# Adaptive attention and routed FFN on 32 x 64 tokens: third pair's masked scores ahead of gated z, bias behind the b_lo work, last regrouping over two queues, first m's operands in pieces

## Chip, cores and metric

The kernel runs on one core of a Trainium2 chip, in one launch. The metric is the device time of a run in microseconds. The page and the trace come from one profiled execution of the same program.

## What is computed

The input x has 32 rows of 64 tokens x 1024 features in float32. Two residual blocks follow each other, each with a conditioned map in front (cut from the reference):

```python
# block 1: a 64x64 matrix per row, mixed from 8 kernels by a small conditioned MLP
att = softmax(gelu(gelu(emb @ W0 + b0) @ W1 + b1) @ W2 + b2)
y   = einsum('boi,bih->boh', att @ weight, x) + (att @ bias_k)[:, :, None]
Q, K, V = y * q_sign, y * k_sign, y * v_sign            # per head, 4 heads of 256 features
scores = einsum('bthd,bshd->bhts', Q, K) * scale
attn   = where(causal, sigmoid(scores * 4), 0)
x = x + einsum('bhts,bshd->bthd', attn, V)
# block 2: a grouped convolution of 9 taps over the features, then a routed low-rank map
c = conv1d(x, weight, groups=4) + (cond @ c_weight.T)[:, :, None] + bias
gate = softmax over the 16 largest of c @ Wq.T @ keys.T, 0 for the others (64 experts)
z = (c @ A.T) * gate (8 columns an expert)
x = x + z @ B.T * 2
```

## The kernel before

Two rows (128 tokens) form a pair; there are 16 pairs. Each pair passes three stages, and `run(eng, step)` calls `step(a, c, f)` on every engine with the pair in stage a (conditioned map and attention), the pair behind it in stage c (convolution) and the one behind that in f (router and FFN). The first four steps are written out, a hardware loop (`Fori`) runs the middle ones, and the last two are written out again. In each step an engine works down its own list in order, and engines wait for each other on semaphores. The step that is_first(f) selects has the third pair in a, the second in c and the first in f.

Products that need precision split both operands in a rounded part (`_hi`, float32r) and the remainder (`_lo`) and sum three products. So A (`a_raw`, 528 columns by 8 quarters of features, loaded in PIECES = 4 pieces), B (`b_raw`, 4 pieces), x, c, the mixed scores m and the gated z all have a high and a low tile. ACT makes the high ones (`a_high`, `b_high`, `m_out`, `zt_high`, `conv_high`); DVE or POOL subtract for the low ones (`a_low`, `b_low`, `m_low`, `zt_low`, `x_low`, `conv_low`).

The order of work that the change touches:

- Stage a: PE `y_product` (L1206, weights wt_sb), DVE `y_out` (L880), POOL `bind_k` (L517), PE `scores` (L1224), ACT `scores_tanh` (L695), DVE `masked` (L958 attnT; L965 cprod and L974 cvec, which carry the bias), PE `m_product` (L1235, weights wn_sb), ACT `m_out` (L704) and DVE `m_low` (L1006), PE `attn_x` (L1250), DVE `attn_out` (L1036) and `residual` (L1048). For the first pair DVE makes m_hi of its second row itself (L1000).
- Stage c: `regroup` copies x1 through 16-partition pieces into xg, eight transfers a pair, all on SP's queue (L364) but for the first pair's second row and three of the second pair's, which ACT issues (L630, L672). PE `conv` (L1267), DVE `conv_out` (L991), ACT `conv_high`, POOL `conv_low` (L548).
- Stage f: PE `z_product` (L1335 to L1344) with the router's two small products inside it, ACT `query_out` and `router_exp` (L688), DVE `router` (L914 to L949: top 16, gate, then zg), PE `turn`, then `out_product` (`out_first` for the first pair, L1307 to L1317, where b_lo is still being made), DVE `final` (L1060).
- The weights of the first pairs don't come from memory: DVE and ACT put them into wt_sb[0] and wn_sb[0] (`pair_weights`, L843, and L602), and DMAs take those of the second and third pair out of agg_sb (L395, L766, L768, L625). The third pair's x is loaded into wk0's place (`x_third_load`).
- ps_y is written by y_product of the pair after the one whose attn_x it holds, so y_product waits for attn_out (r_rdy), half a pair at a time (L1199).

Of the kernel before, what the change touches and what calls it, by code (L numbers as in the profile page):

```python
# [38 lines left out]
Q = 8  # L39
# [37 lines left out]
def adaln_attn_ffn_kernel(nc, x, pack_0, pack_p, pack_k, pack_m, pair_w, toep, a_t, b_t, out):  # L77
    ctx = ExitStack()
    with ctx:
# [158 lines left out]
        m_rdy = sem("m_rdy")  # L238
        mlo_rdy = sem("mlo_rdy")
        xhi_rdy = sem("xhi_rdy")  # L240
        xlo_rdy = sem("xlo_rdy")
# [77 lines left out]
        def _(sp):  # L319
# [36 lines left out]
            def regroup(pair):  # L356

                n, par = number(pair), pair[1]
                wait(sp, x1_rdy, n * 2 + 2)
                wait(sp, c_mm, n * 2)  # L360
                for j in range(1 if is_first(pair) else 2):
                    for g in range(1 if is_second(pair) and j else G):
                        lo = j * S + g * GC
                        sp.dma_start(xg[:, j, g, 0:M + 1],  # L364
                                     x1_sb[par][lo:lo + GC, :, 0:M + 1]).then_inc(xg_in[j * G + g], 16)
# [94 lines left out]
        def _(pool):  # L460
# [69 lines left out]

            def a_low(i):

                qs = slice(i * Q // PIECES, (i + 1) * Q // PIECES)
                pool.wait_ge(a_hi_rdy, i + 1)
                nc.gpsimd.tensor_tensor(a_lo[:, qs], a_raw[:, qs], a_hi[:, qs].bitcast(F32),
                                        ALU.subtract).then_inc(a_lo_pool, 1)
# [15 lines left out]
            def step(a, c, f):  # L552
                if a is not None and not is_third(a):
                    bind_k(a)
                if is_first(a):
                    x_round(1)
                    x_rest_second()
                if is_second(a):
                    pool.wait_ge(c_step, 3)
                    a_low(0)  # L560
                    bind_k((1, 0))
                if is_first(f):
                    pool.wait_ge(c_step, 5)
                if a is not None and not is_first(a) and not is_second(a):
                    x_low(a)
                if is_first(f):
                    pool.wait_ge(b_lo_rdy, PIECES)
                if c is not None and not is_first(c):
                    conv_low(c)
# [5 lines left out]
        def _(act):  # L575
# [30 lines left out]
            act.dma_start(toep_sb[:], toep).then_inc(toep_in, 16)  # L606
            for i in range(1, PIECES):
                a_load(i)
# [57 lines left out]
            def regroup_rest(pair):  # L666

                act.wait_ge(x1_rdy, 4)
                act.wait_ge(c_mm, 2)
                for g in range(1, G):  # L670
                    lo = S + g * GC
                    act.dma_start(xg[:, 1, g, 0:M + 1],  # L672
                                  x1_sb[pair[1]][lo:lo + GC, :, 0:M + 1]).then_inc(xg_in[G + g], 16)
# [57 lines left out]
            def step(a, c, f):  # L731
# [7 lines left out]
                if f is not None:  # L739
                    query_out(f)  # L740
                if is_first(f):
                    regroup_rest(c)
# [4 lines left out]
                if a is not None:  # L747
                    scores_tanh(a)
                if is_first(a):
                    x_third_load()  # L750
                    agg_out(0, 0)
                if is_first(c):
# [9 lines left out]
                if is_first(a):  # L762
                    agg_out(0, 1)
                    act.wait_ge(zeros, 1)
                    act.wait_ge(agg_rdy[0], 2)
                    act.dma_start(wt_sb[1][0:S, 0:S], agg_sb[0][2:P:B, :]).then_inc(wt_in[1], 16)  # L766
                    for j in range(2):
                        act.dma_start(wt_sb[0][j * S:(j + 1) * S, j * S:(j + 1) * S],  # L768
                                      agg_sb[0][4 + j:P:B, :]).then_inc(wt_in[0], 16)
                    agg_out(1, 0)  # L770
                    agg_out(1, 1)
# [19 lines left out]
        def _(dve):  # L791
# [41 lines left out]
            def pair_weights(form, dst, done):  # L833


                nc.vector.scalar_tensor_tensor(out=wk_prod[form], in0=wk0[:, form], scalar=cinv[:],
                                               in1=ps_c[1][:, 0:NK].unsqueeze(1).to_broadcast([P, S, NK]),
                                               op0=ALU.mult, op1=ALU.mult).then_inc(wk_step, 1)
                dve.wait_ge(wk_step, form + 1)
                nc.vector.reduce_sum(wkc[:, form], wk_prod[form], AX.X).then_inc(wkc_rdy, 1)  # L840
                dve.wait_ge(wkc_rdy, form + 1)
                for lo in ((0,), (0, S))[form]:
                    nc.vector.tensor_copy(dst[0][lo:lo + S, lo:lo + S], wkc[lo:lo + S, form]).then_inc(done, 1)  # L843

# [15 lines left out]
            def a_low(i):  # L860
                qs = slice(i * Q // PIECES, (i + 1) * Q // PIECES)
                dve.wait_ge(a_hi_rdy, i + 1)
# [43 lines left out]
            def router(f):  # L906
# [30 lines left out]
                                        ALU.mult, ALU.mult).then_inc(gate_rdy, 1)  # L937

                wait(dve, gate_rdy, n + 1)
                wait(dve, t_mm, n)  # L940
# [10 lines left out]
            def masked(pair):  # L951

                n = number(pair)
                if is_first(pair):
# [4 lines left out]
                                               in1=mask_st[:].unsqueeze(1).to_broadcast([P, H, S]),  # L959
                                               op0=ALU.add, op1=ALU.mult).then_inc(attn_rdy, 1)  # L960
                if is_first(pair):
                    bias_mask(pair, 0)
# [33 lines left out]
            def m_low(pair):  # L996
# [6 lines left out]
                wait(dve, ax_mm, n * 2)  # L1003
                for j in range(2):
                    rows = slice(j * S, (j + 1) * S)
                    nc.vector.tensor_tensor(m_lo[rows, :, rows], ps_s[rows, 0:H * S]  # L1006
                                            .rearrange("p (h t) -> p h t", h=H),
                                            m_hi[rows, :, rows].bitcast(F32), ALU.subtract).then_inc(mlo_rdy, 1)

# [54 lines left out]
            def step(a, c, f):  # L1064
# [18 lines left out]
                if f is not None:  # L1083
                    router(f)
                if is_last(f):
                    final((f[0], 0), 1)
                if a is not None:
                    masked(a)
# [14 lines left out]
                if is_first(f):  # L1103
                    b_low(0)
                    b_low(1)
                if is_first(a):
                    dve.wait_ge(vb_in, 16)
                if a is not None:
                    attn_out(a, range(2))
                if is_first(f):  # L1110
                    b_low(2)
                    b_low(3)
                if a is not None:
                    attn_out(a, range(2, H))
                if f is not None:
# [12 lines left out]
        def _(pe):  # L1128
# [109 lines left out]
            def attn_x(pair):  # L1238
# [6 lines left out]
                for h, i in ((0, 0), (0, 1), (2, 0), (2, 1), (0, 2), (1, 0), (1, 1), (1, 2),  # L1245
                             (2, 2), (3, 0), (3, 1), (3, 2)):
                    if (h, i) == (0, 2):
                        wait(pe, mlo_rdy, n * 2 + 2)
# [153 lines left out]
            def step(a, c, f):  # L1402
# [6 lines left out]
                elif f is not None:  # L1409
                    if is_second(f):  # L1410
                        pe.wait_ge(a_lo_pool, 1)
                        pe.wait_ge(a_lo_rdy, PIECES - 1)
# [109 lines left out]
```

## Time and profile before

| | us |
|---|---|
| runs of the kernel before, median (lowest to highest) | 353.46 (353.09 to 353.98), 3 runs |
| the profiled execution | 353.48 |
| its span, first to last instruction | 351.6 |
| busy: PE / DVE / POOL / ACT | 345.4 / 229.7 / 110.9 / 84.4 |

PE's granted clock is at its full level in every slice of the span. The page sets out busy time by engine (part 1), the span in slices (part 2), the chain that ended last (part 4) and groups of instructions by line (part 5). The timeline lists instructions by start, with the idle time in front of them and what ended it in square brackets. PE is matmuls, PEld the weight loads ahead of them, ACTq and SPq the issuing of DMAs.

### The profile page before, as it was taken

The page shows a single profiled execution, that of the slowest core. Times are in us where ns is not written, and L with a number is a line of the kernel's source. Part 1 is how long each engine was busy: PE and PEld are TensorE (multiplying, and loading weights), DVE is VectorE, ACT ScalarE, POOL GpSimd, SP SyncE. Part 2 cuts the span into 40 slices and gives each one's busy share as a digit, 9 for nine tenths or more (in the row PEclk, how much of TensorE's full clock was granted, in tenths as well). Part 3 has the DMA queues.
Part 4 walks back from the last instruction along what each step waited for, and adds up shares of the span by engine and source line. Part 5 has one row for each costly group of instructions (what it writes and reads, how often), then busy time and mean ns, then how long its engine had stood idle before and what let it go on. Part 6 is the DMA issues. An engine that isn't in the chain of part 4 may idle for free.

```text
span 351.6 us, 8063 instructions
## 1 busy us (share of the span) xinstructions
PE 345.4 (98%) x2811; PEld 320.4 (91%) x2811; DVE 229.7 (65%) x635; ACT 84.4 (24%) x169; POOL 110.9 (32%) x84
## 2 busy tenths in 40 slices
PE   7999999999999999999999999999999999999996
PEld 6789889999899999989899998989999898999895
DVE  5878997847565674756568475655847565583543
ACT  5325460402213040221304022130402213030210
POOL 4345027132242413224241322424132242411110
PEclk9999999999999999999999999999999999999999
DMA  6968545324242433414252251424225142502202
GB/s 222 363 181 251 115 152 118 87 82 88 95 77 86 103 82 88 107 58 84 79 111 78 85 111 60 82 74 111 83 86 110 55 87 76 106 5 80 42 30 91
DMA packets 41319, 35.87 MB, mean 102 GB/s; under 512 B 16400, under 2 KB 33368, under 8 KB 41304
## 3 DMA queue, kind: packets, MB, share of 16 engines
q1 hardware_dynamic: 38516, 29.82, 33.4%
q10 hardware_dynamic: 2788, 5.85, 5.0%
q8 instruction: 9, 0.15, 0.2%
q14 instruction: 6, 0.05, 0.1%
HBM read 17.65 MB, written 9.46 MB: 77 GB/s over the span
## 4 chain that ended last, share of the span: by engine, by line
PE 90%; DVE 5%; SPq 1%; DMA 1%; issue 1%; ACT 1%; POOL 0%; ACTq 0%; DVEq 0%; POOLq 0%
PE ps_c L1267 16%; PE ps_y L1206 8%; PE ps_z L1335 7%; PE ps_z L1392 7%; PE ps_z L1391 7%; PE ps_z L1396 7%; PE ps_z L1344 7%; PE ps_z L1336 7%; PE ps_y L1250 6%; PE ps_s L1224 4%; PE ps_s L1235 2%; PE ps_t L1352 2%; SPq L364 1%; DMA xg<-x_sb 1%; DVE a_lo L863 1%
## 5 line engine op out<-in xcount | busy, mean ns | idle before, releaser
L548 POOL TENSOR_TENSOR c_lo<-c_sb,c_hi 128x1024 fp32r<-128x1024 f32 x15 | 36.0, 2399 | 126.6 <-ACT c_hi L729 120.0
L1267 PE MATMUL ps_c<-toep_sb,xg 128*128 128x128 f32 x512 | 64.4, 278 | 0.4 <-DMA xg<-x_sb 0.4
L1267 PEld LDWEIGHTS ps_c<-toep_sb,xg 128*128 128x128 f32 x512 | 59.9, 191 | 1.7 <-DMA xg<-x_sb 0.5
L1335 PE MATMUL ps_z<-a_hi,c_hi 128*128 128x264 f32 x224 | 60.0, 300 | 0.0
L517 POOL TENSOR_TENSOR kT<-yT,qk 128x512 f32<-128x512 f32 (+1 forms) x32 | 32.2, 1027 | 79.0 <-DVE yT L880 79.0
L1336 PE MATMUL ps_z<-a_lo,c_hi 128*128 128x264 f32 x224 | 56.6, 283 | 0.0
L1060 DVE TENSOR_TENSOR o_sb<-ps_z,x_sb 128x512 f32<-128x512 f32 x30 | 20.7, 691 | 49.2 <-PE ps_z L1396 49.2
L1391 PE MATMUL ps_z<-b_hi,zt_hi 128*128 128x512 f32 x112 | 43.7, 390 | 0.0
L1392 PE MATMUL ps_z<-b_lo,zt_hi 128*128 128x512 f32 x112 | 43.7, 390 | 0.0
L1336 PEld LDWEIGHTS ps_z<-a_lo,c_hi 128*128 128x128 f32 x224 | 42.3, 189 | 0.0
L1335 PEld LDWEIGHTS ps_z<-a_hi,c_hi 128*128 128x128 f32 x224 | 42.2, 188 | 0.0
L680 ACT ACTIVATE q_sb<-ps_z 128x16 f32<-128x16 f32 x15 | 2.8, 184 | 124.1 <-PE ps_z L1344 120.2
L1344 PE MATMUL ps_z<-a_hi,c_lo 128*128 128x264 f32 x224 | 31.8, 284 | 0.0
L542 POOL TENSOR_TENSOR x_lo<-x_sb,x_hi 128x1024 fp32r<-128x1024 f32 x13 | 31.0, 2386 | 0.0
L1396 PE MATMUL ps_z<-b_hi,zt_lo 128*128 128x512 f32 x112 | 30.2, 390 | 0.0
L1036 DVE SCALAR_TENSOR_TENSOR r_sb<-ps_y,cvec,vb 128x256 f32<-128x256 f32 x64 | 26.7, 479 | 4.1 <-PE ps_y L1250 3.4
L1344 PEld LDWEIGHTS ps_z<-a_hi,c_lo 128*128 128x128 f32 x224 | 29.2, 188 | 0.0
L1206 PEld LDWEIGHTS ps_y<-wt_sb,x_sb 128*128 128x128 f32 x220 | 27.9, 199 | 1.5 <-issue 0.4
L914 DVE COPY rs<-ps_t 128x64 f32<-128x64 f32 x16 | 3.6, 225 | 38.5 <-PE ps_t L1283 38.4
L1206 PE MATMUL ps_y<-wt_sb,x_sb 128*128 128x128 f32 x220 | 28.2, 283 | 0.3 <-ACT wt_sb L602 0.3
L1396 PEld LDWEIGHTS ps_z<-b_hi,zt_lo 128*128 128x128 f32 x112 | 20.9, 188 | 4.3
L1391 PEld LDWEIGHTS ps_z<-b_hi,zt_hi 128*128 128x128 f32 x112 | 21.1, 188 | 3.8
(192 smaller groups left out, 570.1 us busy)
## 6 DMA issues: line engine op xcount, KB each, us to landing
out<-o_sb SPq DMA_DIRECT2D x31, 256.0 KB, 2.0
xg<-x_sb SPq DMA_DIRECT2D x121, 64.5 KB, 2.5
x_sb<-in_x SPq DMA_DIRECT2D x15, 512.0 KB, 3.5
a_raw<-in_a_t ACTq DMA_DIRECT2D x4, 528.0 KB, 6.4
b_raw<-in_b_t ACTq DMA_DIRECT2D x4, 512.0 KB, 6.1
bias_bc<-bias_d SPq DMA_DIRECT2D x31, 64.0 KB, 3.2
wk<-in_pair_w SPq DMA_DIRECT2D x2, 256.0 KB, 4.6
toep_sb<-in_toep ACTq DMA_DIRECT2D x1, 512.0 KB, 4.1
```

The costliest lines, as they stand in the source:

```text
L517: return nc.gpsimd.tensor_tensor(kT[:, tiles], yT[:, tiles], qk[:, tiles].unsqueeze(2).to_broadcast([P, count, P]), ALU.mult)
L542: nc.gpsimd.tensor_tensor(x_lo[par][:], x_of(pair)[:], x_hi[par][:].bitcast(F32), ALU.subtract).then_inc(xlo_rdy, 1)
L548: nc.gpsimd.tensor_tensor(c_lo[:], c_sb[:], c_hi[:].bitcast(F32), ALU.subtract).then_inc(clo_rdy, 1)
L1036: nc.vector.scalar_tensor_tensor(out=r_sb[:, h, :], in0=ps_y[h // 2][:, (h % 2) * HD:(h % 2 + 1) * HD], scalar=cvec[:, h:h + 1], in1=vb[:, ...
L1206: last = nc.tensor.matmul(out_k, x_of(pair)[:, h, half * P:(half + 1) * P], wt_sb[par][:], start=True, stop=True)
L1267: last = nc.tensor.matmul(ps_c[j][:, g * P:(g + 1) * P], xg[:, j, g, k:k + M], toep_sb[:, g, k, :], start=(k == 0), stop=(k == 1))
L1335: nc.tensor.matmul(bank, c_hi[:, q, :], a_hi[:, q, cols], start=(q == 0), stop=False)
L1336: nc.tensor.matmul(bank, c_hi[:, q, :], a_lo[:, q, cols], start=False, stop=False)
L1344: last = nc.tensor.matmul(bank, c_lo[:, q, :], a_hi[:, q, cols], start=False, stop=(q == Q - 1))
L1391: nc.tensor.matmul(ps_z[j][:], zt_hi[:, k, :], b_hi[:, k, cols], start=(k == 0), stop=False)
L1392: nc.tensor.matmul(ps_z[j][:], zt_hi[:, k, :], b_lo[:, k, cols], start=False, stop=False)
L1396: last = nc.tensor.matmul(ps_z[j][:], zt_lo[:, k, :], b_hi[:, k, cols], start=False, stop=(k == NT - 1))
```

## The change

1. In the first step, DVE copies only the first half of wkc into wn_sb[0]; ACT copies the second half after its tanh. ACT's `x_third_load` moves behind `agg_out(0, 0)`.
2. In the first step, `m_low` subtracts heads 0 and 1 first and heads 2 and 3 then, and PE waits for the former ahead of (0, 2) (new semaphore mlo_first) and for the latter ahead of (2, 2).
3. The last of A's four loads leaves ACT's queue behind the weight transfers L766 and L768.
4. `a_low` of the second piece is shared: POOL does its second quarter after the third pair's bind_k.
5. In the third pair's step, `masked` makes attnT ahead of `gated` (the two zg, now a function of their own), and the bias part (cprod, cvec) comes after all four `b_low`. `attn_out` follows in one go. POOL's `x_low` waits for attnT in place of cprod.
6. In the last pair's step, ACT issues three of the eight transfers of `regroup`.

```diff
@@ sync: regroup
-                    for g in range(1 if is_second(pair) and j else G):
+                    for g in range(1 if (is_second(pair) or is_last(pair)) and j else G):
@@ gpsimd
-                    a_low(0)
+                    a_low(0, slice(0, 2))
                     bind_k((1, 0))
+                    a_low(1, slice(2, 3))
                 if is_first(f):
-                    pool.wait_ge(c_step, 5)
+                    pool.wait_ge(attn_rdy, 3)
@@ scalar
-            for i in range(1, PIECES):
+            for i in range(1, PIECES - 1):
                 a_load(i)
...
             def regroup_rest(pair):
-                act.wait_ge(x1_rdy, 4)
-                act.wait_ge(c_mm, 2)
+                n = number(pair)
+                act.wait_ge(x1_rdy, n * 2 + 2)
+                act.wait_ge(c_mm, n * 2)
...
-                if is_first(f):
+                if is_first(f) or is_last(c):
                     regroup_rest(c)
...
                 if is_first(a):
+                    act.wait_ge(wkc_rdy, 2)
+                    nc.scalar.activation(wn_sb[0][S:P, S:P], wkc[S:P, 1], ACT.Copy).then_inc(wn0_rdy, 1)
+                    agg_out(0, 0)
                     x_third_load()
-                    agg_out(0, 0)
...
                         act.dma_start(wt_sb[0][j * S:(j + 1) * S, j * S:(j + 1) * S],
                                       agg_sb[0][4 + j:P:B, :]).then_inc(wt_in[0], 16)
+                    a_load(PIECES - 1)
                     agg_out(1, 0)
@@ vector
-                for lo in ((0,), (0, S))[form]:
-                    nc.vector.tensor_copy(dst[0][lo:lo + S, lo:lo + S], wkc[lo:lo + S, form]).then_inc(done, 1)
+                nc.vector.tensor_copy(dst[0][0:S, 0:S], wkc[0:S, form]).then_inc(done, 1)
...
             def a_low(i):
-                qs = slice(i * Q // PIECES, (i + 1) * Q // PIECES)
+                qs = slice(i * Q // PIECES + (i == 1), (i + 1) * Q // PIECES)
...
+            def gated(f):
+                n = number(f)
                 wait(dve, gate_rdy, n + 1)
...
+                if not is_third(pair):
+                    bias_part(pair)
+
+            def bias_part(pair):
...
-                for j in range(2):
-                    rows = slice(j * S, (j + 1) * S)
-                    nc.vector.tensor_tensor(m_lo[rows, :, rows], ps_s[rows, 0:H * S]
-                                            .rearrange("p (h t) -> p h t", h=H),
-                                            m_hi[rows, :, rows].bitcast(F32), ALU.subtract).then_inc(mlo_rdy, 1)
+                for heads in (((0, 2), (2, H)) if is_first(pair) else ((0, H),)):
+                    hs = slice(*heads)
+                    for j in range(2):
+                        rows = slice(j * S, (j + 1) * S)
+                        nc.vector.tensor_tensor(m_lo[rows, hs, rows], ps_s[rows, heads[0] * S:heads[1] * S]
+                                                .rearrange("p (h t) -> p h t", t=S),
+                                                m_hi[rows, hs, rows].bitcast(F32), ALU.subtract
+                                                ).then_inc(mlo_rdy if heads[1] == H else mlo_first, 1)
...
                     router(f)
+                if is_first(f):
+                    masked(a)
+                if f is not None:
+                    gated(f)
...
-                if a is not None:
+                if a is not None and not is_first(f):
                     masked(a)
...
                 if is_first(f):
-                    b_low(0)
-                    b_low(1)
+                    for i in range(PIECES):
+                        b_low(i)
+                    bias_part(a)
...
                 if a is not None:
-                    attn_out(a, range(2))
-                if is_first(f):
-                    b_low(2)
-                    b_low(3)
-                if a is not None:
-                    attn_out(a, range(2, H))
+                    attn_out(a, range(H))
@@ tensor: attn_x, and the wait for a_lo in front of the second pair's z_product
-                    if (h, i) == (0, 2):
+                    if (h, i) == (0, 2) and is_first(pair):
+                        pe.wait_ge(mlo_first, 2)
+                    if (h, i) == ((2, 2) if is_first(pair) else (0, 2)):
                         wait(pe, mlo_rdy, n * 2 + 2)
...
-                        pe.wait_ge(a_lo_pool, 1)
+                        pe.wait_ge(a_lo_pool, 2)
```

## Rows read from the trace of the kernel before

**Rows 1.** The page: part 1 for PE, part 4 by engine.

```profile
PE 345.4 (98%) x2811; PEld 320.4 (91%) x2811; DVE 229.7 (65%) x635; ACT 84.4 (24%) x169; POOL 110.9 (32%) x84
...
PE 90%; DVE 5%; SPq 1%; DMA 1%; issue 1%; ACT 1%; POOL 0%; ACTq 0%; DVEq 0%; POOLq 0%
```

**Rows 2.** One wait of PE's weight loads: total us, times, longest.

```profile
PEld ps_z L1317 <- DVE b_lo L868: 0.3, 1, 0.3
```

**Rows 3.** Timeline, first pair: start, us, engine, line, operation, [idle before, releaser].

```profile
15.08 0.38 ACT L695 ACTIVATE th<-ps_s 128x256 f32<-128x256 f32 x1 [0.39 <-PE ps_s L1224]
...
15.21 0.41 DVE L843 COPY wn_sb<-wkc 64x64 f32<-64x64 f32 x2
...
17.41 0.88 DVE L1006 TENSOR_TENSOR m_lo<-ps_s,m_hi 64x256 fp32r<-64x256 f32 x2
...
18.34 0.19 PEld L1250 LDWEIGHTS ps_y<-x_hi,m_lo 128*128 128x128 f32 x1 [0.31 <-DVE m_lo L1006]
...
21.30 1.86 PEld L1206 LDWEIGHTS ps_z<-wt_sb,x_sb 128*128 128x128 f32 x16 [0.41 <-issue]
```

**Rows 4.** DMA issues (KB, us to landing), one stretch (DMA share, GB/s last), timeline.

```profile
vb<-vb_d SPq DMA_DIRECT2D x1, 512.0 KB, 8.1
...
18.00:19.00 1.00, 0.90 (x8) 0.69 (x7) 0.71 (x2) 0.39 (x1) 1.00 (x1) 1.00 1.00 408
...
22.69 1.39 DVE L880 TENSOR_TENSOR yT<-ps_z,bias_bc 128x512 f32<-128x512 f32 x2 [0.24 <-DMA bias_bc<-bias_d]
```

**Rows 5.** Timeline, the step with the third pair in stage a.

```profile
41.98 2.01 ACT L638 ACTIVATE b_hi<-b_raw 128x1024 fp32r<-128x1024 f32 x2 [0.67 <-issue]
...
42.80 0.42 DVE L965 SCALAR_TENSOR_TENSOR cprod<-th,bm 128x256 f32<-128x256 f32 x1
...
42.99 0.30 PEld L1235 LDWEIGHTS ps_s<-attnT,wn_sb 128*128 128x128 f32 x2 [0.38 <-issue]
...
43.25 0.42 DVE L974 TENSOR_REDUCE cvec<-cprod 128x4 f32<-128x256 f32 x1
...
43.89 0.76 ACT L704 ACTIVATE m_hi<-ps_s 64x256 fp32r<-64x256 f32 x2
...
44.68 0.88 DVE L1006 TENSOR_TENSOR m_lo<-ps_s,m_hi 64x256 fp32r<-64x256 f32 x2 [0.42 <-ACT m_hi L704]
...
46.80 2.35 DVE L868 TENSOR_TENSOR b_lo<-b_raw,b_hi 128x1024 fp32r<-128x1024 f32 x2
...
49.06 0.87 DVE L1036 SCALAR_TENSOR_TENSOR r_sb<-ps_y,cvec,vb 128x256 f32<-128x256 f32 x2
...
52.83 1.95 PE L1206 MATMUL ps_y<-wt_sb,x_sb 128*128 128x128 f32 x16
```

**Rows 6.** Timeline, DVE and POOL side by side.

```profile
40.46 0.22 DVE L927 TENSOR_TENSOR rs<-rs 128x64 f32<-128x64 f32 x1
...
52.12 0.87 DVE L1036 SCALAR_TENSOR_TENSOR r_sb<-ps_y,cvec,vb 128x256 f32<-128x256 f32 x2
...
52.28 2.37 POOL L548 TENSOR_TENSOR c_lo<-c_sb,c_hi 128x1024 fp32r<-128x1024 f32 x1 [6.62 <-DVE b_lo L868]
...
60.85 0.68 DVE L927 TENSOR_TENSOR rs<-rs 128x64 f32<-128x64 f32 x1
```

**Rows 7.** The chain's last issue and DMA (start, us), then the timeline, last pair's conv and z.

```profile
325.97 0.60 SPq L364
326.61 3.63 DMA xg<-x_sb
...
330.15 0.69 DVE L1014 TENSOR_TENSOR zt_lo<-ps_t,zt_hi 128x512 fp32r<-128x512 f32 x1 [1.17 <-ACT zt_hi L711]
...
330.28 0.52 PEld L1267 LDWEIGHTS ps_c<-toep_sb,xg 128*128 128x128 f32 x4 [0.55 <-DMA xg<-x_sb]
...
333.00 2.39 POOL L548 TENSOR_TENSOR c_lo<-c_sb,c_hi 128x1024 fp32r<-128x1024 f32 x1 [15.28 <-ACT c_hi L729]
...
335.44 1.04 PEld L1344 LDWEIGHTS ps_y<-a_hi,c_lo 128*128 128x128 f32 x8
```

More of the change, by code:

```diff
@@ L239, in adaln_attn_ffn_kernel @@
         mlo_rdy = sem("mlo_rdy")
+        mlo_first = sem("mlo_first")
         xhi_rdy = sem("xhi_rdy")
@@ L529, in bind_k, with a_low @@
                         bind(4 * j, 4).then_inc(k_rdy, 1)
-            def a_low(i):
-                qs = slice(i * Q // PIECES, (i + 1) * Q // PIECES)
+            def a_low(i, qs):
                 pool.wait_ge(a_hi_rdy, i + 1)
@@ L860, in a_low @@
             def a_low(i):
-                qs = slice(i * Q // PIECES, (i + 1) * Q // PIECES)
+                qs = slice(i * Q // PIECES + (i == 1), (i + 1) * Q // PIECES)
                 dve.wait_ge(a_hi_rdy, i + 1)
@@ L960, in masked @@
                                                op0=ALU.add, op1=ALU.mult).then_inc(attn_rdy, 1)
+                if not is_third(pair):
+                    bias_part(pair)
+            def bias_part(pair):
+                n = number(pair)
                 if is_first(pair):
```

## The prediction

> **What bounds the kernel now.** I read the page first, then PE's waits, then the timeline of the stretches the diff touches, then the chain at the end. PE is busy for 98% of the span and carries 90% of the chain that ended last [rows 1]. All arithmetic on PE stays as it is, so the change can only win or lose in holes of PE. The pairs in the loop are untouched: what moves lies in the first 60 us and in the last 30. The holes there are small: 0.31 us in the first pair's attn_x, where PE waits for m_lo [rows 3]; a gap of 0.41 us in front of the second pair's y_product, put down to issue [rows 3]; one of 0.38 before m_product of the third pair [rows 5]; 0.3 us for the last b_lo [rows 2] and 0.55 for the last xg [rows 7]. The profiled execution took 353.48 us for a span of 351.6, the median of the runs is 353.46, so a change of the span can be read against either. A measurement can tell about 0.3%, 1.06 us, from no change.
>
> **First pair, wn_sb's second half on ACT.** DVE copies twice from 15.21 (0.41 for two, so the second costs 0.2) and then makes attnT; tanh is ready at 15.08 + 0.38 = 15.46 [rows 3]. With one copy less, attnT starts about 0.15 earlier. ACT is free after tanh, and even a copy of twice DVE's 0.2 ends before attnT does (15.50 + 0.42). m_product, m_hi and m_low follow: 0.15.
>
> **First pair, m_lo in pieces.** Now two halves of 0.44 each [rows 3] hold the third matmul until 18.34. Four quarters: a row of 256 columns takes 0.44 and one of 64 takes 0.2 (the copies) [rows 3], so 128 columns are taken at 0.30, starting 0.26 apart. Start 17.26 (the 0.15 above), heads 0 and 1 done at 17.26 + 0.26 + 0.30 = 17.82, PE at 17.87 in place of 18.34. The wait for the rest stands three matmuls further on: ready 17.26 + 3 x 0.26 + 0.30 = 18.34, PE there at 18.39 where it was at about 18.81. Gain 0.42 in all, the 0.15 included.
>
> **First pair, a quarter of A loaded later.** The 0.42 reaches the end only if the second pair's y_product follows. Its weights leave for wt_sb after agg_out, at 18.48, and PE loads its first weights at 21.30 behind a hole of 0.41 [rows 3]; I read that as this transfer, for x has long been there. The DMA engines are full at 18 to 19 us (share 1.00) [rows 4], behind three quarters of a_raw, toep, vb and the third x. vb alone takes 8.1 us to land [rows 4]. The last quarter of a_raw, 528 KB at 408 GB/s [rows 4], is 1.3 us of full engines; moved behind the three weight transfers it leaves them a nearly free machine. Bounds: if the landing only follows its earlier issue, 0.15; if it no longer binds, 0.42 plus the hole, of which the matmuls behind it feel 0.2: 0.62. With the waits further on (the second pair's yT waited 0.24 for bias_bc [rows 4], an xg inside its conv some 0.2), at most 1.0. But the deferred load now runs from about 20.3 beside bias_bc, wn_sb and the first xg, which takes some of this back. I take 0.6, nearest to the hole being closed, range 0.15 to 1.0. DVE's a_low for the second quarter halves, as POOL takes the other half after its second kT; three a_low become two and a half, 0.6 less on DVE, which was behind PE at the router. The router starts about 0.4 earlier, yet tanh still waits for PE's scores, so nothing beyond the next step comes of it.
>
> **Third pair, masked ahead of gated.** attnT now goes before the two zg, and cprod and cvec go away from here. m_product's first weight load was at 42.99 behind a hole of 0.38 [rows 5]; now it follows conv with the usual 0.05 or so. POOL's x_lo, released by attnT rather than by cprod, starts 1.4 earlier and binds nothing. PE is 0.33 ahead.
>
> **The b_lo work in one row, bias behind it.** PE's hole of 0.3 before the last b_lo goes [rows 2]: without attn_out between them b_lo is done 0.8 earlier. But the fourth pair's y_product writes ps_y and waits until attn_out has read heads 0 and 1 (r_rdy 10). Before, these stood after two b_low, at 49.06 [rows 5], long before PE. Now they stand behind four b_low and the bias. Does DVE's row itself start earlier? No: m_low waits for m_hi on ACT, and ACT does two b_high first, from 41.98 to 43.99, m_hi at 43.89 [rows 5]; they start when PE's scores are done and their loads are issued, which none of this moves. m_low 44.68, zt_low, conv_out, b_low 46.80 keep their places against the scores. Two b_low take 2.26 from start to start (46.80 to 49.06) [rows 5], four 4.53: cprod at 51.33. cprod to cvec 0.45 (42.80 to 43.25) [rows 5], cvec 0.42 and its semaphore 0.03: attn_out at 52.23. Two heads, 0.39 and 0.48: 53.10. PE's first matmul of y_product ran from 52.83 [rows 5] and could now be at 52.83 - 0.3 - 0.33 = 52.2; it starts at 53.2 and has waited 1.0 us. So the two gains of this step are both eaten and 0.36 is lost. That is the new wait, and it is the step I am surest of.
>
> **What follows.** final, residual and yT of the fourth pair come about 0.5 later, then POOL's kT and x_lo. In this step x_lo already holds up DVE: a tensor_tensor of 128x64 with both inputs in SBUF takes 0.68 while x_lo runs [rows 6], against 0.22 for the same instruction without it. With x_lo later by 0.54 and PE by 0.36, attnT of that pair, just in time now, is late by some 0.2 (bounds 0 and 0.3). Sum of the middle: +0.54.
>
> **Last pair's regroup over two queues.** SP issues eight xg, 0.64 apart (325.97 to 326.61); the last starts at 326.61 and lands 3.63 later [rows 7], PE's last conv waits until 330.28, 0.55 us after the weight load before it [rows 7]. With three issued by ACT from about 324.05 (after qT, before the router's exp), the last starts near 325.4, and even at 3.6 us it is there at 329.0: no wait. These issues push the router's exp back by some 0.6 us, and DVE wants its result three short instructions later, about as much. Next late: zt_low 330.15 with 0.69 keeps conv_out at 330.76 where it was 331.13 [rows 7]; behind it c_hi and POOL's c_lo, which ended at 333.00 + 2.39 = 335.39 just as PE began with it at 335.44 [rows 7]. So 0.37 of some 0.5 arrives.
>
> The Trainium skill, page "DMA: Bandwidth & Descriptors", section "Issuing engines are not separate DMA queues", says that issuing from several engines only saves the sequencer's time. The rows agree as far as they go: it is the issues, 0.64 apart, that this saves. If it saved nothing, the sum would lose its 0.37.
>
> **Sum.** -0.6 + 0.54 - 0.37 = -0.43: 353.48 - 0.43 = 353.05, say 353.1. Bounds of the terms: -1.0 + 0.36 - 0.5 = -1.1 and -0.15 + 0.66 - 0.0 = +0.5.
>
> **Rivals.**
> 1. The wait for attn_out does not arise, because ACT's b_high and with them DVE's row come forward too, or the row is shorter than its parts. Then the middle is -0.6 instead of +0.54: -0.6 - 0.6 - 0.37 = -1.6, 351.9. For it: PE, DVE and ACT all hang on the same scores, and DVE gains 0.8 by dropping cprod and cvec. Against it: m_low waits 0.42 for ACT's m_hi today [rows 5], so what DVE saves is idle.
> 2. The start gives nearly nothing: y_product's weights land as late as before, or the deferred load of A takes back what it frees. Then -0.15 + 0.54 - 0.37 = 0: 353.5.
> 3. Slower: POOL gets in ahead of cprod. The last b_low releases POOL's c_lo, and cprod has both inputs in SBUF. Today POOL starts 0.08 after b_lo ends (52.20 to 52.28) [rows 6], and DVE starts its next instruction 0.08 before that end (52.12) [rows 6]. If c_lo is first, cprod is held for its 2.37 [rows 6], as the 128x64 above was held by x_lo, and PE's wait grows by as much: -0.43 + 2.4 = +2.0, 355.5, and more if residual is held too. It decides from the moment POOL starts before DVE; 0.16 stands against it.
>
> The Trainium skill, page "SBUF — State Buffer", section "Who interferes with whom", calls the port pair of DVE and GpSimd an exclusive lock that goes to whichever instruction starts first. The held tensor_tensor agrees with it; by this rule the order decides between 353.1 and 355.5.
>
> **How the numbers follow.** Forecast 353.1 with chance 0.56; rival 1 0.16; rival 2 0.18; rival 3 0.07; 0.03 for something unseen on either side. The forecast's and rival 2's bounds reach 352.3 to 354.0; to leave out no more than 2 in 10 the range goes down to rival 1's 351.9 and up a little past the bound, 351.9 to 354.1. Faster by over 1.06 us (under 352.4): rival 1 and the forecast's lower tail, 0.20. Slower (over 354.5): rival 3 and half of the unseen, 0.09. Between: 0.71.
>
> **What would show it.** attn_x of the first pair without a hole over 0.1; y_product of the second about 0.6 earlier and without its 0.41; m_product of the third right behind conv; no wait for b_lo; in its place PE idle about 1.0 us before the fourth pair's y_product, released by DVE's attn_out; cprod 0.42 long with c_lo behind it, not 2.8; PE's last conv without a wait for xg, and L1344's first weight load on c_lo. The forecast is wrong if that 1.0 us is missing or is 3 us, or if the second pair's weights still land at 21.

## Result, and the profile after

The changed kernel took 357.31 us, median of four runs (356.89 to 357.77), beside 353.27 (352.82 to 353.98) of the kernel before: ratio 1.0113, 95% interval 1.0100 to 1.0126. It is about 4 us slower, where 353.1 was predicted and 354.1 was the end of the range. The profiled execution took 357.77 us for a span of 355.7, 4.1 more than before.

The page, part 1 for PE and part 4 by engine, against [rows 1]:

```profile
PE 346.3 (97%) x2811; PEld 321.4 (90%) x2811; DVE 229.0 (64%) x636; ACT 85.1 (24%) x170; POOL 112.4 (32%) x85
...
PE 90%; DVE 3%; DMA 2%; ACT 1%; SPq 1%; issue 1%; POOL 0%; ACTq 0%; DVEq 0%; POOLq 0%
```

PE has the same 2811 matmuls and is 0.9 us longer busy with them: 4.1 us are new, of which 3.2 are holes of PE and 0.9 longer work. The waits of the changed kernel (engine, tile, line, releaser: total us, times, longest) have one row that the prediction doesn't have, the wait for xg, and the one that it forecast for its middle:

```profile
PE ps_c L1283 <- DMA xg<-x_sb: 3.0, 1, 3.0
...
PE ps_y L1220 <- DVE r_sb L1050: 0.7, 1, 0.7
```

The timeline of the start, to be read against [rows 3] and [rows 4]:

```profile
17.36 1.25 DVE L1019 TENSOR_TENSOR m_lo<-ps_s,m_hi 64x128 fp32r<-64x128 f32 x4
...
18.03 0.19 PEld L1266 LDWEIGHTS ps_y<-x_hi,m_lo 128*128 128x128 f32 x1
...
20.73 0.47 ACTq L579 DMA_DIRECT2D a_raw<-in_a_t  x1
...
20.90 1.86 PEld L1220 LDWEIGHTS ps_z<-wt_sb,x_sb 128*128 128x128 f32 x16 [0.16 <-issue]
...
22.65 3.09 SPq L365 DMA_DIRECT2D xg<-x_sb  x4
...
23.53 3.27 ACTq L631 DMA_DIRECT2D xg<-x_sb  x4
...
29.00 3.18 PE L1283 MATMUL ps_c<-toep_sb,xg 128*128 128x128 f32 x16 [2.99 <-DMA xg<-x_sb]
...
31.97 1.06 PE L1249 MATMUL ps_s<-attnT,wn_sb 128*128 128x256 f32 x2
...
34.74 0.19 PEld L1266 LDWEIGHTS ps_y<-x_hi,m_hi 128*128 128x128 f32 x1
```

The same three, conv, m_product and attn_x of the second pair, in the kernel before:

```profile
26.23 2.29 PE L1267 MATMUL ps_c<-toep_sb,xg 128*128 128x128 f32 x16
28.36 0.60 PE L1235 MATMUL ps_s<-attnT,wn_sb 128*128 128x256 f32 x2
...
30.47 0.19 PEld L1250 LDWEIGHTS ps_y<-x_hi,m_hi 128*128 128x128 f32 x1
```

And from the chain that ended last in the changed kernel (start, us), the first xg, from its issue to its landing:

```profile
22.65 6.31 DMA xg<-x_sb
```

Down to 25 us the kernel is ahead: y_product's weight load is at 20.90 (21.30 before) and its hole has shrunk from 0.41 to 0.16. Then PE stands still for 2.99 us in front of the first conv, for the first xg, and when it begins it is slow: 16 matmuls of conv in 3.18 us and two of m_product in 1.06; the same two take 0.60 one step later. The windows of this stretch (after the busy times: PE's granted clock, share of the DMA engines, GB/s), against [rows 4]:

```profile
22.00:23.00 1.00, 1.00 (x11) 1.00 (x10) 0.75 (x2) 0.34 (x1) 0.00 (x0) 1.00 0.05 13
23.00:24.00 1.00, 1.00 (x11) 1.00 (x10) 1.00 (x3) 0.00 (x0) 0.76 (x1) 1.00 0.27 82
24.00:25.00 1.00, 1.00 (x17) 0.88 (x17) 0.97 (x2) 0.00 (x0) 1.00 (x2) 1.00 0.84 317
25.00:26.00 1.00, 1.00 (x29) 0.76 (x24) 0.36 (x1) 0.00 (x0) 0.28 (x1) 1.00 1.06 387
26.00:27.00 1.00, 0.02 (x2) 0.00 (x0) 0.00 (x0) 0.10 (x1) 0.00 (x0) 1.00 1.06 324
...
30.00:31.00 1.00, 1.00 (x6) 0.90 (x5) 0.00 (x0) 0.00 (x0) 1.00 (x2) 0.50 0.67 205
```

The quarter of A issued at 20.73 seems not to run at once. The DMA engines are nearly idle from 22 to 24 and full from 25 on, while the eight xg are being issued too (22.65 to 26.8); the load lands at about 27, the first xg at 28.96. DMA issues from 20 to 30 us (KB each, us to landing) say the same; before, an xg of this stretch landed after 3.1 to 3.4 us in the median and bias_bc after 3.4:

```profile
a_raw<-in_a_t ACTq DMA_DIRECT2D x1, 528.0 KB, 6.3
...
xg<-x_sb SPq DMA_DIRECT2D x4, 64.5 KB, 6.0
xg<-x_sb ACTq DMA_DIRECT2D x4, 64.5 KB, 5.4
bias_bc<-bias_d SPq DMA_DIRECT2D x3, 64.0 KB, 5.9
```

PE's granted clock falls to its half level (1.2 GHz) behind the long hole, from 30 to 33 us. From before to after, conv goes from 26.23 to 29.00 (+2.77), m_product from 28.36 to 31.97 (+3.61), attn_x from 30.47 to 34.74 (+4.27). The hole of 2.99, less the 0.40 by which PE was ahead at the scores and with 0.18 of other gaps, makes the 2.8; the 1.5 behind it come while the clock is low.

The third pair's step and the start of the next one, against [rows 5], [rows 6] and the third pair's scores in the kernel before:

```profile
39.67 1.15 PE L1224 MATMUL ps_s<-yT,kT 128*64 128x64 f32 x32
```

In the changed kernel:

```profile
43.84 1.15 PE L1238 MATMUL ps_s<-yT,kT 128*64 128x64 f32 x32
...
46.81 0.60 PE L1249 MATMUL ps_s<-attnT,wn_sb 128*128 128x256 f32 x2
...
55.31 0.42 DVE L976 SCALAR_TENSOR_TENSOR cprod<-th,bm 128x256 f32<-128x256 f32 x1
55.48 2.49 POOL L548 TENSOR_TENSOR c_lo<-c_sb,c_hi 128x1024 fp32r<-128x1024 f32 x1 [7.15 <-DVE b_lo L872]
55.77 0.42 DVE L985 TENSOR_REDUCE cvec<-cprod 128x4 f32<-128x256 f32 x1
56.23 1.66 DVE L1050 SCALAR_TENSOR_TENSOR r_sb<-ps_y,cvec,vb 128x256 f32<-128x256 f32 x4
...
57.25 2.02 PE L1220 MATMUL ps_y<-wt_sb,x_sb 128*128 128x128 f32 x16 [0.74 <-DVE r_sb L1050]
```

And the last pair, against [rows 7]:

```profile
328.33 1.89 ACTq L674 DMA_DIRECT2D xg<-x_sb  x3
...
330.73 2.84 PE L1283 MATMUL ps_c<-toep_sb,xg 128*128 128x128 f32 x24
...
333.84 1.06 PE L1283 MATMUL ps_c<-toep_sb,xg 128*128 128x128 f32 x8
```

PE's distance to the kernel before is +4.17 at the third pair's scores (39.67 before, 43.84 now), +4.42 at the fourth pair's y_product (52.83, 57.25), +4.52 at the last conv (326.21, 330.73), and +4.1 at the end of the span. So the start costs 4.2, the middle 0.25, and the end gives 0.4.

### The profile page after: what moved, and what is told of

Read it like the earlier page. It is cut to its first block, busy times and chain, and to the rows that moved or that the text cites. A ratio compares the mean times of both kernels' runs of the same rounds, so it can differ in the third digit from the quotient of the medians.

```text
span 355.7 us, 8051 instructions
## 1 busy us (share of the span) xinstructions
PE 346.3 (97%) x2811; PEld 321.4 (90%) x2811; DVE 229.0 (64%) x636; ACT 85.1 (24%) x170; POOL 112.4 (32%) x85
## 4 chain that ended last, share of the span: by engine, by line
PE 90%; DVE 3%; DMA 2%; ACT 1%; SPq 1%; issue 1%; POOL 0%; ACTq 0%; DVEq 0%; POOLq 0%
PE ps_c L1283 16%; PE ps_z L1351 8%; PE ps_z L1360 8%; PE ps_z L1352 8%; PE ps_z L1408 7%; PE ps_z L1407 7%; PE ps_y L1220 7%; PE ps_z L1412 7%; PE ps_y L1266 6%; PE ps_s L1238 5%; PE ps_s L1249 2%; PE ps_z L1309 2%; DMA xg<-x_sb 2%; PE ps_t L1368 2%; DVE b_lo L872 1%
## 5 line engine op out<-in xcount | busy, mean ns | idle before, releaser
L1283 PE MATMUL ps_c<-toep_sb,xg 128*128 128x128 f32 x512 | 65.3, 281 | 3.0 <-DMA xg<-x_sb 3.0
L1283 PEld LDWEIGHTS ps_c<-toep_sb,xg 128*128 128x128 f32 x512 | 61.0, 195 | 4.4 <-DMA xg<-x_sb 3.1
L1074 DVE TENSOR_TENSOR o_sb<-ps_z,x_sb 128x512 f32<-128x512 f32 x30 | 20.7, 691 | 50.1 <-PE ps_z L1412 50.1
L1220 PEld LDWEIGHTS ps_y<-wt_sb,x_sb 128*128 128x128 f32 x220 | 27.8, 199 | 2.5 <-issue 1.6
L1002 DVE TENSOR_TENSOR c_sb<-ps_c,bias_bc 128x512 f32<-128x512 f32 x32 | 22.0, 687 | 4.9 <-PE ps_c L1283 4.5
```

Of the source, the lines that this page charges most:

```text
L1220: last = nc.tensor.matmul(out_k, x_of(pair)[:, h, half * P:(half + 1) * P], wt_sb[par][:], start=True, stop=True)
L1283: last = nc.tensor.matmul(ps_c[j][:, g * P:(g + 1) * P], xg[:, j, g, k:k + M], toep_sb[:, g, k, :], start=(k == 0), stop=(k == 1))
```

## Experiments

Ratios are to the kernel before, measured beside each version, with their 95% interval; 0.001 is 0.35 us. Each version has one trace, of one of its runs.

### The deferred quarter of A

The theory formed from the trace ("theory D" in the expectations): the late load crowds the first xg, and PE's wait then costs twice, once as a wait and once by the clock. The rivals ("theory X"): the third x's load, moved behind agg_out, or the edits at DVE do it. First, the quarter goes back to its early place, all else as changed (**a_early**), and alone into its late place, all else as before (**only_a_late**).

```diff
-            for i in range(1, PIECES - 1):
+            for i in range(1, PIECES):
                 a_load(i)
...
-                    a_load(PIECES - 1)
                     agg_out(1, 0)
```

> The changed kernel with the last quarter of A loaded where it was before (right after the other three), all else as changed. Theory D (the deferred load holds up the transfers around it, and the first xg with them): the first xg of the second pair lands some 3 us after its issue instead of 6.3, PE's 3.0 us wait and the half clock after it are gone; the second pair's y_product falls back to about 21.2. With the wait for attn_out left in and the last regroup's gain: 353.0 to 353.6 us. Theory X (moving the third x's load towards the xg does it, or something else in the diff): PE still waits 3 us and the time stays near 357.

> The kernel before with one edit: the last quarter of A is loaded behind the three weight transfers. Theory D: PE waits about 3 us for the first xg and runs at half clock behind it, 356.5 to 358 us. Theory X: no wait, 353.2 us or a little less.

a_early: 353.96 us, 1.0003 [0.9993, 1.0012]; with this one load back nearly all of the loss is gone. It is still above the 353.0 to 353.6 that was expected; in its trace the second pair's y_product comes later than expected (about 21.2), behind a hole:

```profile
21.81 2.02 PE L1219 MATMUL ps_z<-wt_sb,x_sb 128*128 128x128 f32 x16 [0.74 <-issue]
```

only_a_late: 355.44 us (354.25 to 358.10), 1.0059 [1.0027, 1.0091]. Its timeline has the wait and no other part of the change:

```profile
28.80 2.06 PE L1268 MATMUL ps_c<-toep_sb,xg 128*128 128x128 f32 x16 [2.75 <-DMA xg<-x_sb]
...
32.83 0.36 PE L1251 MATMUL ps_y<-x_hi,m_hi 128*128 128x256 f32 x1
```

In this execution the clock stays full: conv takes 2.06, and from its start to attn_x PE takes 4.03 us, where the changed kernel takes 5.77 (29.00 to 34.77). The low clock costs 1.7 us in that stretch. The median is below the 356.5 to 358 expected. Of its eight runs five have a mean granted clock of 1.000 and take 354.25 to 355.71; three have 0.994 or 0.995 and take 357.12 to 358.10. With the clock held, the late load alone costs 0.5 to 2 us; the three others lie 2.6 us higher by their medians. In all four runs of the changed kernel it fell (0.994, 0.995).

**x3_back** puts the third x's load back to its old place in the changed kernel, **start_back** does the same in a_early.

```diff
                 if is_first(a):
+                    x_third_load()
                     act.wait_ge(wkc_rdy, 2)
...
                     agg_out(0, 0)
-                    x_third_load()
```

> The changed kernel with the third x's load issued where it was before, ahead of agg_out. Theory D: 357 us, within 0.5 of the changed kernel. Theory X: the wait for xg goes or halves, 353 to 355 us.

> a_early with the third x's load also issued where it was before. In a_early the second pair's y_product waits 0.7 us, and its weights are issued right behind that load on ACT's queue. If that load stands in their way, its earlier issue brings y_product from 21.8 to 21.1 or 21.3 and the time to 353.3 to 353.6. If the weights are late because all four quarters of A run ahead of them, nothing changes: 354.0.

x3_back: 355.35 us (353.96 to 358.40), 1.0050 [1.0024, 1.0075]; its profiled execution, the slowest of its ten, has nearly the same wait (2.67 us), and its conv took 3.78. There the clock fell in the hole itself, at about 27.8 us, while PE had been idle since 26.0, and conv to attn_x took 6.89 us (28.65 to 35.54), 2.9 more than at full clock. It is the pattern of only_a_late: six runs at full clock, 353.96 to 355.55, four at 0.990 to 0.995, 356.68 to 358.40. The old order of the loads doesn't remove the wait, but neither expectation holds: with the third x's load in its old place the late quarter costs 1.0050 and 1.0059 (only_a_late), with that load moved 1.0113, and these intervals don't overlap. So the two moves together cost about twice what the late quarter costs without the other. Part of it is that the clock holds in 11 of the 18 runs with the old order and in none of the four with the new one. It isn't all: at full clock the runs with the old order lie at most 2.0 us above the kernel before, and fill_wait below, with the new order and a full clock, 3.0. Why the order matters isn't shown. start_back: 353.87 us, 1.0016 [1.0005, 1.0028], nothing gained on a_early: without the late quarter the place of the third x's load makes no difference that shows.

**fill_wait** leaves everything as changed, but PE does 24 matmuls that nothing reads in front of that conv.

```diff
+                if is_first(c):
+                    keep_busy(12)
                 if c is not None:
                     conv(c, 0, G)
```

> The changed kernel with 12 products of ones with ones added on PE, between the second pair's scores and its conv, where PE waits for the first xg (they fill about 2.7 of the 3 us, and write a bank that nothing reads then). The wait itself stays. If the half clock behind the wait is a matter of its own that the idle stretch brings on, the clock stays at full level, conv and m_product behind it take their usual 1.95 and 0.60 us, and the time falls by 1.2 to 1.6 us, to about 355.9. If the slow matmuls are late transfers, or the clock falls whatever PE does: 357.3 as before.

```profile
25.85 2.94 PE L1147 MATMUL ps_t<-ones 128*128 128x128 f32 x24
28.65 2.05 PE L1283 MATMUL ps_c<-toep_sb,xg 128*128 128x128 f32 x16
30.54 0.60 PE L1249 MATMUL ps_s<-attnT,wn_sb 128*128 128x256 f32 x2
...
32.68 0.36 PE L1266 MATMUL ps_y<-x_hi,m_hi 128*128 128x256 f32 x1
```

356.26 us (356.20 to 356.80), 1.0085 [1.0064, 1.0106], at full clock in all four runs. PE is kept busy through the hole and conv and m_product have their usual 2.05 and 0.60. The wait is still there, only filled; what went is the half clock. It is worth 0.0028 or 1.0 us by the two ratios, whose intervals overlap, and 1.7 by the traces, conv to attn_x again 4.03 us for 5.77. (The spans differ by only 1.4, 354.3 for 355.7; fill_wait's trace has a wait of 0.45 us for an xg of the last pair that the changed kernel's has not.) So the wait costs the larger part.

Where the load could go instead, and what of it sets the price: **a_behind_xg** issues it behind ACT's four xg; **half_late** issues half of it late (264 KB), **late_split** all of it late as two loads of 264 KB, **late_double** two quarters late (1056 KB).

```diff
@@ a_behind_xg
                     regroup_second(c)
+                    a_load(PIECES - 1)
@@ half_late: a_raw[:, 6:7] early; late_split: both here
-                    a_load(PIECES - 1)
+                    act.dma_start(a_raw[:, 7:8], a_t[:, 7:8]).then_inc(a_in[3], 16)
@@ late_double
+                    a_load(PIECES - 2)
                     a_load(PIECES - 1)
```

> The changed kernel with the deferred quarter of A moved once more, behind ACT's four xg of the second pair. Theory D, if what counts is only what stands in front of the xg: the first xg lands within 3.5 us of its issue, y_product keeps its 0.35, the time is 352.7 to 353.3 us, unless the load now lands after 34 us and the first z waits for it (then up to 355). If the load disturbs whatever runs beside it, the second row's xg or agg_t come late instead: 354 to 356.

> The changed kernel with only half of the deferred quarter of A (the last eighth, 264 KB) loaded late, the other half with the early ones. If the bytes of the deferred load are what stands in the way, the first xg lands about 4.5 us after its issue instead of 6.3, PE waits about 1.4 us and the time is near 355. If any large load in that place stalls the transfers by a fixed time, the first xg still takes about 6 us and PE waits 2.7 to 3: 355.5 to 357.5 us.

> The changed kernel with the deferred quarter of A as two loads of 264 KB, one behind the other at the late place, in place of one of 528 KB. If the late bytes set the wait of conv for xg, it is as in the changed kernel: about 3 us of wait, ratio 1.011 (perhaps 0.002 more, as ACT issues its xg 0.5 us later). If the size of one load sets it (one of 264 KB late gave 0.4 us of wait), conv waits about 0.4 to 1 us: 1.003.

> The changed kernel with two quarters of A late instead of one, 1056 KB. If each late byte costs time of the DMA engines in front of xg, the wait grows from 3.0 by at least the 1.3 us that 528 KB take at 408 GB/s, and by what half the quarter cost (2.4 us from 264 to 528 KB) up to 4.8 more: ratio 1.015 to 1.025. If the delay is a fixed price of a large load late on the queue, the wait stays at 3 us: 1.011 to 1.013.

PE's first conv and the wait ahead of it in half_late, late_split and late_double, in this order:

```profile
26.67 2.57 PE L1284 MATMUL ps_c<-toep_sb,xg 128*128 128x128 f32 x16 [0.37 <-DMA xg<-x_sb]
```

```profile
28.11 3.40 PE L1284 MATMUL ps_c<-toep_sb,xg 128*128 128x128 f32 x16 [1.77 <-DMA xg<-x_sb]
```

```profile
30.17 3.17 PE L1284 MATMUL ps_c<-toep_sb,xg 128*128 128x128 f32 x16 [3.69 <-DMA xg<-x_sb]
```

| late at 20.6 to 21 us | us | ratio | wait for the first xg | SP's xg land in |
|---|---|---|---|---|
| nothing (a_early) | 353.96 | 1.0003 [0.9993, 1.0012] | none | 3.1 |
| 264 KB (half_late) | 354.16 | 1.0022 [1.0012, 1.0032] | 0.37 | 3.6 |
| 2 x 264 KB (late_split) | 355.21 | 1.0042 [1.0020, 1.0065] | 1.77 | 4.3 |
| 528 KB (changed kernel) | 357.31 | 1.0113 [1.0100, 1.0126] | 2.99 | 6.0 |
| 2 x 528 KB (late_double) | 359.77 | 1.0177 [1.0137, 1.0217] | 3.69 | 6.3 |

More late bytes, a longer wait, but not in proportion. The waits are of one run each: late_split's is of one at the low clock (356.71), half_late's of its second slowest, and half_late waits another 0.46 us for m_lo in attn_x. For late_split the bytes' expectation (1.011) fell: the same 528 KB cost less in two loads than in one. Its ratio includes the 1.003 of the other, its wait, nearly five times half_late's, is outside the 0.4 to 1 us of it. late_double's ratio is as the bytes had it, its further wait for xg, 0.7 us, isn't: by the windows PE was already idle in 0.27 of 24 to 25 us and in 0.22 of the next, ahead of that wait, released by POOL's kT. What makes the engines idle between issue and rush isn't settled.

a_behind_xg: 355.99 us, 1.0069 [1.0048, 1.0090]. The first xg land in 3.2 again, and the wait moves on: PE waits 0.28 for the first xg, 0.69 for a later one and 1.15 for the second pair's m_lo:

```profile
28.44 0.71 PE L1283 MATMUL ps_c<-toep_sb,xg 128*128 128x128 f32 x4 [0.69 <-DMA xg<-x_sb]
...
32.99 0.38 PE L1266 MATMUL ps_y<-x_hi,m_lo 128*128 128x256 f32 x1 [1.15 <-DVE m_lo L1019]
```

It is the second branch of the expectation, at its upper end. So the load has its price at both late places tried, although the windows of the kernel before show DMA shares under one half from 19 to 23 us. Later places were not tried.

### The middle and the end

**middle_only** is the kernel before with part 5 alone, **end_only** with part 6 alone; the edits are those of the change's diff.

> The kernel before with part 5 alone: masked ahead of gated in the third pair's step, the bias part behind four b_low, attn_out in one go, x_lo on attnT. By the prediction's step +0.54 us (ratio 1.0015, y_product of the fourth pair behind a wait of 1.0 us for attn_out); by the changed kernel's trace, where the wait was 0.74, +0.25 to +0.3 (1.0008). By rival 1 -0.6 (0.998).

> The kernel before with part 6 alone: the last pair's regroup over two queues. If the size read off the changed kernel's trace is right (PE's offset fell from +4.52 at the last conv to +4.17 at the end), the last conv has no wait for xg and the time falls by 0.35 us: ratio 0.999. If the two queues take back at the router what they save, 1.000.

middle_only: 354.29 us, 1.0018 [1.0008, 1.0028], so +0.64 us (0.28 to 0.99); the prediction's +0.54 stands. Its rows:

```profile
51.42 0.42 DVE L972 SCALAR_TENSOR_TENSOR cprod<-th,bm 128x256 f32<-128x256 f32 x1
51.59 2.49 POOL L548 TENSOR_TENSOR c_lo<-c_sb,c_hi 128x1024 fp32r<-128x1024 f32 x1 [6.95 <-DVE b_lo L868]
...
53.36 2.02 PE L1213 MATMUL ps_y<-wt_sb,x_sb 128*128 128x128 f32 x16 [0.92 <-DVE r_sb L1043]
```

From the third pair's scores to y_product PE takes 13.59 us (39.77 to 53.36), 13.16 before (39.67 to 52.83): +0.43, for a forecast of +0.36. Over the other traces that stretch is 13.37 to 13.58 us with part 5 as changed and 13.02 and 13.03 in the two that leave it out.

end_only: 353.75 us, 0.9998 [0.9989, 1.0007]. The last conv has no wait,

```profile
329.68 1.06 PE L1268 MATMUL ps_c<-toep_sb,xg 128*128 128x128 f32 x8
```

and from the conv before it to the end of the span it is 24.93 us (326.57 to 351.5), where it was 25.39 (326.21 to 351.6). The stretch is 24.93 to 25.04 us in twelve traces with part 6 and 25.27 to 25.39 in the three without it; only fill_wait, with its wait of 0.45, stands outside. The traces show a gain of 0.3 to 0.4; the ratio is inconclusive, its interval ends at -0.39 us.

**bias_early** and **mid_end** put the third pair's bias part right behind the two zg, ahead of m_low and the b_lo row, x_low waiting for cprod as before. bias_early is a_early otherwise; mid_end has the start of the kernel before. bias_early5 is bias_early measured again, beside more runs of the kernel before.

```diff
                 if f is not None:
                     gated(f)
+                if is_first(f):
+                    bias_part(a)
...
                     for i in range(PIECES):
                         b_low(i)
-                    bias_part(a)
```

> a_early with cprod and cvec put right behind the gated z, ahead of conv_out, where DVE then waits for ACT's m_hi, and POOL's x_lo released by cprod again; all four b_low still in one row, attn_out behind them. The theory of the prediction (cprod and cvec behind b_low are 0.9 us of the wait before the fourth pair's y_product): the wait goes from about 0.9 to under 0.2, y_product comes 0.7 to 0.9 us earlier, and the time falls by as much against a_early, to 353.1 to 353.3. Rival: the two simply push m_low and b_low back by their own 0.85 and y_product stays where it was, 354.0.

> The kernel before with parts 5 and 6, and the third pair's bias part right behind the two zg, ahead of m_low and of the four b_low; x_low waits for cprod as before. All of the start is as before. If the wait for attn_out came from the bias part behind the b_lo row, it is gone here, the holes of 0.38 and 0.3 stay closed, and with the end's 0.35 the time falls by 1.0 us: ratio 0.997. If the bias part in that place delays m_low and so PE, what is won at m_product is lost there: 0.999.

> The same placing of the bias part with the start of the changed kernel, all of A loaded early, in more rounds. Against the kernel without the start's parts it tells what parts 1, 2 and 4 are worth by themselves: with a gain of 0.15 to 0.3 us at attn_x that reaches the end it is that much faster (0.996 to 0.997); if y_product's weights bind whatever is done ahead of them, equal; with the third x's load later on the queue slower by up to 0.5 us (0.9985).

bias_early: 352.94 us, 0.9991 [0.9981, 1.0001]; again: 353.06, 0.9981 [0.9972, 0.9990], where 0.996 to 0.997 was expected if the start's gain reaches the end. mid_end: 353.65, 0.9992 [0.9983, 1.0001], where 0.997 was expected. The rows of bias_early5:

```profile
42.33 0.41 DVE L975 SCALAR_TENSOR_TENSOR cprod<-th,bm 128x256 f32<-128x256 f32 x1
42.56 0.30 PEld L1249 LDWEIGHTS ps_s<-attnT,wn_sb 128*128 128x128 f32 x2
...
52.13 1.87 PEld L1220 LDWEIGHTS ps_y<-wt_sb,x_sb 128*128 128x128 f32 x16 [0.15 <-issue]
52.24 1.95 PE L1220 MATMUL ps_y<-wt_sb,x_sb 128*128 128x128 f32 x16
```

Scores to y_product is 12.54 us (39.70 to 52.24): 0.62 less than before and 1.05 less than in middle_only. cprod and cvec run in a pause of DVE, m_product keeps its place, the b_lo row is undisturbed and nothing waits at its end. bias_early5 is the one version whose interval lies wholly below the kernel before. What separates it from mid_end, the start's parts 1, 2 and 4 with A early, is 0.4 us by the ratios and 0.6 by the medians, which the intervals don't quite tell from nothing.

The traces show where mid_end loses: its stretch is 12.89 us (40.53 to 53.42), 0.35 more than in bias_early5, and attn_x waits there for POOL's x_lo:

```profile
46.45 0.19 PEld L1259 LDWEIGHTS ps_y<-x_hi,m_hi 128*128 128x128 f32 x1 [0.32 <-POOL x_lo L542]
```

x_lo waits for cprod, and cprod begins 3.00 us after the scores in mid_end and 2.63 in bias_early5. In mid_end DVE ends the router later against the scores (attnT, which follows it, 2.00 us after them for 1.62), with more of a_low to do ahead of it. That part 4 brings it forward fits these rows; no run has part 4 alone.

## Why the prediction was wrong, step by step

- **First pair, wn_sb's copy and m_lo in pieces: half of it came.** Forecast 0.42. The copy saved on DVE gave 0.05 and not 0.15: attnT began at 15.60 for 15.65, as it waited for tanh, which came 0.03 later than before. The pieces of m_lo did their part: the third matmul's load moved from 18.34 to 18.03, by 0.31. The four quarters took 1.25 (0.31 apart, where 0.26 was taken, partly from rows of DVE copies), and the wait for the rest took half of it back: the aggregation behind attn_x began at 19.25 for 19.40, 0.15 earlier.
- **First pair, a quarter of A loaded later: the step that failed.** As far as y_product it agrees: 0.35 earlier, hole 0.41 to 0.16. (PE's first matmul of it starts at 20.80 to 21.12 us in the six traces that defer a quarter or more in loads of 528 KB; in the four with the start unchanged the same stands at 20.94 to 21.66, so 0.35 is not more than the spread.) But "the deferred load now runs from about 20.3 beside bias_bc, wn_sb and the first xg, which takes some of this back" put no price on the sentence: it was inside "I take 0.6", with a loss excluded ("range 0.15 to 1.0"), and the same thing in rival 2 was worth 0.6 at most, "takes back what it frees". It measured a wait of 2.99 us for xg and 1.7 of half clock behind it, +4.27 at attn_x. The rows to price it were there: 528 KB are 1.3 us of full engines [rows 4], but a load in company lands late by several (vb 8.1 us [rows 4]), and what is issued behind it, here the first xg with PE 3.4 us away from needing it, lands late with it. 1.3 us was taken as the load's size to the weights it left, and not as its size to the transfers that it joined; and PE's clock was not part of the sum.
- **Third pair, masked ahead of gated: right.** Scores to m_product is 2.97 us (43.84 to 46.81) where it was 3.35: 0.38, for 0.33 forecast.
- **The b_lo work in one row: right in kind, the wait somewhat smaller.** No wait for b_lo is left; y_product waits for attn_out, 0.74 us (1.0 forecast), 0.92 in middle_only; PE lost 0.25 and 0.43 (0.36 forecast). Rival 1, that this wait doesn't arise, fell. Rival 3 fell too: cprod was first by 0.17 us and 0.42 long.
- **What follows: not told apart.** Forecast +0.18 behind y_product; +0.10 in the changed kernel, +0.39 in middle_only (y_product to the last conv 273.48 and 273.77 for 273.38).
- **Last pair's regroup: right in the traces** (0.3 to 0.4 for 0.37), too small for the ratio of end_only.
- **The sum.** -0.6 + 0.54 - 0.37 became +4.2 + 0.35 - 0.4 = +4.15. The kernel without the late load, a_early, measured +0.1 us (-0.25 to +0.42), so even that one isn't the 0.4 faster that the sum gives.

The Trainium skill, page "DMA: Bandwidth & Descriptors", section "Issuing engines are not separate DMA queues", which the prediction used for the end only, bears most on the start: all issuers feed the same 16 engines. The trace agrees: the late load was on ACT's queue, and SP's xg were delayed at least as much (6.0 us) as ACT's own (5.4).

## What to carry to other kernels

A load that is moved out of a busy stretch joins another one: list every transfer issued from its new issue until its landing, and the time at which each is needed, and price it there, by a row of a load that landed in company, not by its bytes at full rate. A hole of PE of some 3 us must be priced with the slow clock that can follow it, 1.0 to 1.7 us here and 2.9 in one trace. Work taken out from between two pieces of a row needs a pause to go to: ahead of the row it cost nothing, behind it 1 us.

## What the runs showed of the hardware that was not expected

- 528 KB issued at 20.7 us seem to have run mostly after 24 (the windows don't tell whose bytes they count): the DMA engines' share was 0.05 and 0.27 in the two windows from 22 to 24, with 13 and 82 GB/s, and then full. One load of 528 KB, in one trace each, delayed the transfers of both queues from 3.1 to about 6 us; the same bytes as two loads, to 4.3.
- The same program had two clocks from run to run: only_a_late held the full clock in five of eight runs, x3_back in six of ten, late_split in seven of ten, with 1.8 to 2.7 us between the medians of the two groups; the low clock cost 1.6 to 2.9 us in the four traces that have it (conv to attn_x against 4.03), which is of that size. It fell behind or within holes of 1.77 to 3.69 us. With nothing or 264 KB late, or the hole filled, every run had 0.999 or 1.000. An edit that leaves PE idle in one place for 2 to 3 us gave a wide distribution here, not one number.
